# Setup of a conditioned residual block with an LSTM: weight chunks loaded in 32-row transfers, early ScalarE work ahead of its load issues, a changed queue order, setup loops written out

## Chip, core and metric

The kernel runs on one core of a Trainium2 chip. The metric is device time in microseconds (us) of one launch.

## What is computed

x has shape (8, 512, 512) (B, T, D), all in float32. The first part is a low-rank conditioned MLP with a residual. The second is an LSTM over the 512 time steps, also with a residual.

```python
c = layernorm(cond) * ln_gamma + ln_beta
h = gelu(c @ W1 + bias1)
w = h @ W2 + bias2                       # W2: 512 x 16384, 33.5 MB
a1, b1, a2, b2 = [t.reshape(B, D, 8) for t in split(w, 4)]
u = einsum('btd,bdr->btr', x, a2)
mid = gelu(x @ base_down + einsum('btr,blr->btl', u, b2))
v = einsum('blr,btl->btr', b1, mid)
x1 = 2*x + mid @ base_up.T + einsum('bkr,btr->btk', a1, v)
# LSTM: for t in 0..511:  a = x1[:, t] @ Wx + b + h @ Wh ; gates ; next c, h ; out[:, t] = x1[:, t] + h
```

Wx and Wh are 512 x 2048, W1, base_up and base_down 512 x 512. The first hidden state of the LSTM is cond itself.

## The kernel before

The program is written out engine by engine, each engine in its own order, with semaphores between them. It has two parts: a setup, and then 512 time steps written out one after another (`step`). Each step waits for the one before through the hidden state, and the preparation of the next block of 16 time steps is cut into slots (`prep`) laid between them. This change touches only the setup.

The setup does the following.

- SyncE (its queue is SP) loads cond, the small vectors, W1 (`w1_sb`, tile `pool_region`), the first block of x (`load_x(0)`, 16 transfers) and then W2 in 16 transfers of 2 MB (tile `w_sb`). W2 comes in four rounds of four column blocks `dc`; the rounds are the four factors, in the order a2, b2, a1, b1. There are four buffers, one for each dc. So the loads of a round wait until TensorE has multiplied the block of the round before: `sp.wait_ge(ada_mm[dc], ...)`.
- ScalarE's queue (ACT) loads the constants, base_up, then the chunks of Wh, base_down and Wx. A chunk `k` of Wh or Wx is 128 rows of 2048 numbers. For a fold of the hidden state its rows are gathered as four groups of 32, by this view, whose first dimension is the group j:

```python
def rows_of_chunk(w, k):
    return w.rearrange("(j k u) g -> k j u g", k=KC, u=GROUP)[k]
```

- There are two staging buffers for the chunks (`stages`, tile `xw`). Each Wh chunk is halved and cast by ScalarE (L342, L344, L346) and its rests are taken by GpSimd (L304, L307), which splits it into three bfloat16 parts. ScalarE then issues the load of a later chunk into the buffer that was freed (L351 to L355). Each Wx chunk is folded by four ScalarE copies (L363), after which the load of chunk k+2 is issued (L367).
- ScalarE also takes the square root of the layer norm (L324), the Gelu of the hidden layer (L329, `hid_t`) and the Gelu of mid for the first block (`gelu_slot(0)`, L334), which stands in its program ahead of the work on the last Wh chunk.
- TensorE turns cond, multiplies by W1 (L404), turns base_up (L415), then for each round does `ada_matrix(r)`: 16 matmuls per block dc against `hid_t` (L434), each block followed by a turn (L445) which VectorE copies out (L659, L667). Between rounds 1 and 2 stands the first block's mid and most of x1; after round 3 come v, the rest of x1, and the products of x1 with Wx (L502), which need all Wx chunks folded (`wx_folded`). Then the first time step begins (L522).

Of the kernel before, what the change touches and what calls it, by code (L numbers as in the profile page):

```python
# [57 lines left out]
def folded(ap):  # L58

    return ap.rearrange("p (j k u) -> p k j u", j=NG, u=GROUP)  # L60


def by_fold(ap):

    return ap.rearrange("p (k j u) -> p k j u", j=NG, u=GROUP)


def cond_residual_lstm(nc, x, cond, base_up, base_down, ln_gamma, ln_beta, w1, bias1, w2, bias2,
# [15 lines left out]
    with ExitStack() as ctx:  # L84
# [144 lines left out]

            return ap.rearrange("p (a k u) -> p k a u", k=KC, u=GROUP)  # L230

        def rows_of_chunk(w, k):

            return w.rearrange("(j k u) g -> k j u g", k=KC, u=GROUP)[k]

        block = ctx.enter_context(nc.Block())

# [1 line left out]
        @block.sync  # L239
        def _(sp):  # L240
            sp.dma_start(cond_sb[:], cond).then_inc(cond_loaded, 16)
            row = 0
            for src in (ln_gamma, ln_beta, bias1):
                sp.dma_start(vec_rows[row:row + KC], src.rearrange("(c p) -> c p", p=P)).then_inc(small_loaded, 16)
                row += KC
            for g in range(GATES):
                src = bias_g[g * D:g * D + D].rearrange("(j k u) -> k j u", k=KC, u=GROUP)
                sp.dma_start(vec_rows[row:row + KC], src).then_inc(small_loaded, 16)
                row += KC
            QT = GROUP // B  # L250

            def parts(dram, tile, n):

                for j in range(NG):
                    rows = dram[:, bass.ds(n * BT, BT), P * j:P * j + P].rearrange("b (a t) d -> t b a d", t=QT)
                    for t in range(QT):
                        lo = GROUP * j + B * t
                        yield rows[t], tile[lo:lo + B].rearrange("p (a d) -> p a d", d=P)

            def load_x(n):  # L260
                for src, dst in parts(x, x_sb, n):
                    sp.dma_start(dst, src).then_inc(x_loaded, 16)

            def store_y(n):
                sp.wait_ge(y_turned, n * 16 + 16)
                for dst, src in parts(out, y_sb, n):
                    sp.dma_start(dst, src).then_inc(y_stored, 16)

            sp.dma_start(w1_sb, w1.rearrange("(k p) l -> p k l", p=P)).then_inc(w1_loaded, 16)
            load_x(0)  # L270
            w2_view = w2.rearrange("(k p) o -> p k o", p=P)
            COLS = D * R // KC

            def load_w2(dc, q):
                sp.dma_start(w2_sb[dc][:], w2_view[:, :, bass.ds(q * (D * R) + dc * COLS, COLS)]).then_inc(w2_loaded[dc], 16)

            for dc in range(KC):
                load_w2(dc, 2)
            for dc in range(KC):
                sp.wait_ge(ada_mm[dc], 1)  # L280
                load_w2(dc, 3)
            with sp.Fori(0, 2) as q:
                for dc in range(KC):
                    sp.wait_ge(ada_mm[dc], q + 2)
                    load_w2(dc, q)

            sp.wait_ge(x_turned, 16)
            load_x(1)
            for n in range(1, NB - 1):
                sp.wait_ge(x_turned, n * 16 + 16)  # L290
                load_x(n + 1)
                store_y(n - 1)
            store_y(NB - 2)
            store_y(NB - 1)
            sp.wait_ge(y_stored, NB * 16 * NDMA)
# [15 lines left out]
        def _(act):  # L311
# [2 lines left out]
            act.dma_start(pick[:], pick_in).then_inc(consts_loaded, 16)  # L314
            act.dma_start(mask[:], mask_in).then_inc(consts_loaded, 16)
            act.dma_start(bias2_sb[:], bias2.rearrange("(q c p r) -> p q c r", q=4, c=KC, r=R)).then_inc(consts_loaded, 16)
            act.dma_start(up_raw, base_up.rearrange("(k p) l -> p k l", p=P)).then_inc(up_loaded, 16)
            for k in range(2):
                act.dma_start(stages[k], rows_of_chunk(wh, k)).then_inc(wh_loaded[k], 16)
            for k in range(KC):  # L320
                act.dma_start(down_sb[:, k], rows_of_chunk(base_down, k)).then_inc(down_loaded, 16)

            act.wait_ge(ln_var, 1)
            nc.scalar.activation(stat[:, 3:4], stat[:, 2:3], ACT.Sqrt).then_inc(ln_root, 1)  # L324
            act.wait_ge(vecs_ready, 1)
# [2 lines left out]
            for l in range(KC):  # L328
                nc.scalar.activation(hid_t[:, l, 0:B], ps_prep[0][:, l * B:l * B + B], ACT.Gelu,  # L329
                                     bias=bias1_t[:, l:l + 1]).then_inc(hid_ready, 1)  # L330

            def gelu_slot(m16):
                act.wait_ge(prep_mm, m16 + MID_SLOT + 1)
# [3 lines left out]
            for k in range(KC):  # L337
                if k == KC - 1:
                    gelu_slot(0)
                st = stages[k % 2]  # L340
                act.wait_ge(wh_loaded[k % 2], 16 * (k // 2) + 16)
                nc.scalar.mul(st[:, 0:SIG], st[:, 0:SIG], 0.5).then_inc(wh_halved, 1)  # L342
                act.wait_ge(wh_halved, k + 1)
                nc.scalar.copy(wh_parts[:, 0, k], st).then_inc(wh_part1, 1)  # L344
                act.wait_ge(wh_rest1, k + 1)
                nc.scalar.copy(wh_parts[:, 1, k], st).then_inc(wh_part2, 1)  # L346
                if k >= 1:
                    act.wait_ge(wh_split, k)
                    nxt = k + 1
                    if nxt < KC:  # L350
                        act.dma_start(stages[nxt % 2], rows_of_chunk(wh, nxt)).then_inc(wh_loaded[nxt % 2], 16)  # L351
                    else:
                        act.dma_start(stages[0], rows_of_chunk(wx, 0)).then_inc(wx_loaded[0], 16)
            act.wait_ge(wh_split, KC)
            act.dma_start(stages[1], rows_of_chunk(wx, 1)).then_inc(wx_loaded[1], 16)  # L355

            act.wait_ge(up_turned, KC)
            for k in range(KC):
                st = stages[k % 2]
                act.wait_ge(wx_loaded[k % 2], 16 * (k // 2) + 16)  # L360
                for g in range(GATES):
                    cols = slice(g * D, g * D + D)
                    nc.scalar.mul(by_fold(wx_sb[:, k, cols]), folded(st[:, cols]),  # L363
                                  2.0 if g == GATES - 1 else 1.0).then_inc(wx_folded, 1)
                if k + 2 < KC:
                    act.wait_ge(wx_folded, GATES * (k + 1))
                    act.dma_start(st, rows_of_chunk(wx, k + 2)).then_inc(wx_loaded[k % 2], 16)  # L367

            def step(t, s, prepare):
                for nh in pair:  # L370
# [14 lines left out]
        def _(pe):  # L385
# [19 lines left out]
                                 start=(k == 0), stop=(k == KC - 1))  # L405
            last.then_inc(hid_mm, 1)

            pe.wait_ge(up_loaded, 16)
            pe.wait_ge(vecs_ready, 1)
            for l in range(KC):  # L410
                bank = (ps_prep[1], ps_y)[l % 2]
                if l >= 2:
                    pe.wait_ge(up_ready, l - 1)
                for k in range(KC):
                    last = turn(bank[:, k * P:k * P + P], up_raw[:, k, l * P:l * P + P], ident[:])  # L415
                last.then_inc(up_turned, 1)

            def before(sems, r, dc):  # L420

                if dc >= 2:
# [16 lines left out]
            def ada_turn(r, dc):  # L439

                pe.wait_ge(ada_rows[dc], r + 1)
                before(ada_taken, r, dc)
                bank = (ps_turn, ps_prep[0])[dc % 2]
                for i in range(RG):
                    last = nc_mm(bank[:, i * NG * B:(i + 1) * NG * B], ada_row[dc % 2][:, i * P:i * P + P], pick[:],  # L445
                                 start=True, stop=True)
                last.then_inc(ada_turned[dc], 1)

            def ada_matrix(r):
                ada_products(r, 0)  # L450
                for dc in range(1, KC):
                    ada_products(r, dc)
                    ada_turn(r, dc - 1)
                ada_turn(r, KC - 1)

            def turn_rows(q, bank, rounds):

# [86 lines left out]
                    keep_warm()  # L544

            pe.wait_ge(hid_ready, KC)
            ada_matrix(0)
            ada_matrix(1)
            pe.wait_ge(up_ready, KC)
            turn_rows(2, ps_rec[0], 1)  # L550
# [5 lines left out]

            pe.wait_ge(a2_ready, 1)
            pe.wait_ge(rows_ready, 2)
            pe.wait_ge(down_loaded, 16 * KC)
            for k in range(MID_SLOT + 1):  # L560
                prep(0, k, 0, first_banks)
            pe.wait_ge(prep_taken, TAKEN["mid"])
# [1 line left out]
            for l in range(KC):  # L564
                for c in range(KC):
                    low_rank_matmul(l * (KC + 1) + c, *x1_args)
            with pe.Fori(2, 4) as r:
                ada_matrix(r)
            turn_rows(0, ps_prep[1], 4)
            for c in range(KC):  # L570
# [15 lines left out]
        def _(dve):  # L586
# [49 lines left out]
            for nh in pair:  # L636
# [2 lines left out]
                tt(rest1[nh], h2[nh], h2_hi[nh], ALU.subtract).then_inc(h_rest[nh], 1)  # L639
                dve.wait_ge(h_rest[nh], 1)  # L640
                tt(rest2[nh], rest1[nh], rest1_hi[nh], ALU.subtract).then_inc(h_ready[nh], 1)

            for l in range(KC):
                dve.wait_ge(up_turned, l + 1)
                nc.vector.tensor_copy(by_fold(up_t[:, l]), folded((ps_prep[1], ps_y)[l % 2][:])).then_inc(up_ready, 1)


            ts(gate_bias[:, :, GATES - 1], gate_bias[:, :, GATES - 1], 2.0, None, ALU.mult).then_inc(bias_doubled, 1)
            dve.wait_ge(bias_doubled, 1)
# [119 lines left out]
                    prep(t - s + BT, s, 1 - par)  # L769

            ada_matrix(0, 2)
            ada_matrix(1, 3)
            dve.wait_ge(rows_turned, 1)
            nc.vector.tensor_copy(by_fold(a2_t), folded(ps_rec[0][0:BR, :])).then_inc(rows_ready, 1)
# [4 lines left out]
            nc.vector.tensor_copy(ada[:, 2].rearrange("p c r -> p (c r)"), ps_rec[1][:, 0:KC * BR]).then_inc(a2_ready, 1)  # L779
            for k in range(MID_SLOT + 1):  # L780
                prep(0, k, 0, first_banks)
            with dve.Fori(0, 2) as q:
                ada_matrix(q + 2, q)
            dve.wait_ge(rows_turned, 3)
            nc.vector.tensor_copy(by_fold(a1_t[0:BR]), folded(ps_prep[1][0:BR, :])).then_inc(rows_ready, 1)
# [44 lines left out]
```

## Time and profile before

| | |
|---|---|
| median of 3 runs | 2776.48 us (2765.38 to 2777.44) |
| time of the profiled execution | 2777.22 us |
| its span | 2775.3 us |
| first recurrent matmul (end of setup) | 269.78 us |
| PE busy, whole span | 88% |
| DVE / ACT busy, whole span | 72% / 19% |
| granted TensorE clock | 0.80 in setup, 1.00 behind it |

The span is the time on the core from the first instruction to the last. The page cuts it into 40 slices of 69.4 us, so the setup is the first four slices. A busy share of the whole span says little of the setup: there PE is busy 113.6 of 269.8 us.

### The profile page before, as it was taken

The page shows a single profiled execution, that of the slowest core. Times are in us where ns is not written, and L with a number is a line of the kernel's source. Part 1 is how long each engine was busy: PE and PEld are TensorE (multiplying, and loading weights), DVE is VectorE, ACT ScalarE, POOL GpSimd, SP SyncE. Part 2 cuts the span into 40 slices and gives each one's busy share as a digit, 9 for nine tenths or more (in the row PEclk, how much of TensorE's full clock was granted, in tenths as well). Part 3 has the DMA queues.
Part 4 walks back from the last instruction along what each step waited for, and adds up shares of the span by engine and source line. Part 5 has one row for each costly group of instructions (what it writes and reads, how often), then busy time and mean ns, then how long its engine had stood idle before and what let it go on. Part 6 is the DMA issues. An engine that isn't in the chain of part 4 may idle for free. (4 is left out here: it accounts for less than half of the span.)

```text
span 2775.3 us, 125811 instructions
## 1 busy us (share of the span) xinstructions
PE 2448.1 (88%) x57089; PEld 2117.6 (76%) x57089; DVE 1992.0 (72%) x8168; ACT 532.2 (19%) x2115; POOL 33.7 (1%) x12
## 2 busy tenths in 40 slices
PE   2445999999999999999999999999999999999996
PEld 1124888888888888888888888888888888888885
DVE  1101777777777777777777777777777777777776
ACT  0111221122211221122212221122112221122111
POOL 0310000000000000000000000000000000000000
PEclk9777999999999999999999999999999999999999
DMA  7861000000000000000000000000000000000000
GB/s 186 244 180 56 3 11 11 11 11 11 11 6 8 11 11 11 11 11 11 11 6 8 11 11 11 11 11 11 11 6 7 11 11 11 11 11 11 7 6 7
DMA packets 55135, 70.14 MB, mean 25 GB/s; under 512 B 10868, under 2 KB 43840, under 8 KB 53576
## 3 DMA queue, kind: packets, MB, share of 16 engines
q1 hardware_dynamic: 50056, 51.44, 7.0%
q10 hardware_dynamic: 4544, 10.67, 1.4%
q8 instruction: 445, 7.29, 1.1%
q14 instruction: 90, 0.74, 0.1%
HBM read 53.69 MB, written 8.39 MB: 22 GB/s over the span
## 5 line engine op out<-in xcount | busy, mean ns | idle before, releaser
L522 PE MATMUL ps_rec<-wh_parts,h_sb 128*32 128x256 bf16 x49152 | 1446.1, 274 | 160.1 <-DVE h_sb L745 152.5
L522 PEld LDWEIGHTS ps_rec<-wh_parts,h_sb 128*32 128x32 bf16 x49152 | 1224.1, 97 | 335.5 <-DVE h_sb L745 257.5
L714 DVE STREAM_TRANSPOSE xw<-ps_rec 128x256 f32<-128x256 f32 x1024 | 453.7, 443 | 283.7 <-PE ps_rec L522 283.7
L720 DVE TENSOR_REDUCE w_sb<-xw 128x64 f32<-128x256 f32 x1024 | 610.9, 597 | 17.6
L372 ACT ACTIVATE gates<-w_sb 128x64 f32<-128x64 f32 x1024 | 262.4, 256 | 1542.6 <-DVE w_sb L720 1542.6
L502 PE MATMUL ps_prep<-pool_region,wx_sb 128*128 128x128 f32 x4096 | 531.9, 282 | 0.9 <-DVE pool_region L699 0.9
L502 PEld LDWEIGHTS ps_prep<-pool_region,wx_sb 128*128 128x128 f32 x4096 | 478.4, 191 | 60.3 <-issue 60.0
L375 ACT ACTIVATE w_sb<-gates 128x16 f32<-128x16 f32 x1024 | 221.0, 216 | 478.7 <-DVE gates L731 478.7
L736 DVE SCALAR_TENSOR_TENSOR h_sb<-gates,w_sb 128x16 f32<-128x16 f32 x1024 | 174.6, 170 | 144.2 <-ACT w_sb L375 144.2
L726 DVE SCALAR_TENSOR_TENSOR w_sb<-gates 128x32 f32<-128x32 f32 x1024 | 196.9, 192 | 16.0
L741 DVE TENSOR_TENSOR h_sb<-h_sb 128x16 f32<-128x16 f32 x1024 | 178.9, 175 | 35.1
L731 DVE SCALAR_TENSOR_TENSOR gates<-w_sb 128x16 f32<-128x16 f32 x1024 | 179.5, 175 | 17.4
L745 DVE TENSOR_TENSOR h_sb<-h_sb 128x16 f32<-128x16 f32 x1024 | 175.7, 172 | 17.6
L473 PE MATMUL ps_y<-pool_region,down_sb 128*128 128x128 f32 x1024 | 152.3, 282 | 0.0
L434 PE MATMUL ps_ada<-w_sb,hid_t 128*32 128x256 f32 x512 | 62.1, 640 | 99.4 <-DMA w_sb<-in_L_cond_W_dram 99.4
L473 PEld LDWEIGHTS ps_y<-pool_region,down_sb 128*128 128x128 f32 x1024 | 129.9, 192 | 13.1 <-issue 13.1
L473 PE MATMUL ps_turn<-pool_region,up_t 128*128 128x128 f32 x992 | 139.2, 278 | 0.0
L473 PEld LDWEIGHTS ps_turn<-pool_region,up_t 128*128 128x128 f32 x992 | 123.0, 192 | 6.6 <-issue 6.6
L659 DVE COPY ada_row<-ps_ada 128x256 f32<-128x256 f32 x16 | 6.8, 425 | 164.9 <-PE ps_ada L434 164.9
L434 PEld LDWEIGHTS ps_ada<-w_sb,hid_t 128*32 128x32 f32 x512 | 18.4, 137 | 133.3 <-DMA w_sb<-in_L_cond_W_dram 104.6
L707 DVE TENSOR_TENSOR xw<-ps_prep,vecs_t 128x256 f32<-128x256 f32 x256 | 107.0, 418 | 12.3 <-PE ps_prep L502 12.3
L764 DVE SCALAR_TENSOR_TENSOR w_sb<-h_sb,pool_region 128x32 f32<-128x32 f32 x512 | 94.4, 184 | 0.0
(96 smaller groups left out, 594.4 us busy)
## 6 DMA issues: line engine op xcount, KB each, us to landing
w_sb<-in_L_cond_W_dram SPq DMA_DIRECT2D x16, 2048.0 KB, 43.6
x_sb<-in_x_dram SPq DMA_DIRECT2D x512, 16.0 KB
out_dram<-w_sb SPq DMA_DIRECT2D x512, 16.0 KB
xw<-in_L_cond_Wh_dram ACTq DMA_DIRECT2D x4, 1024.0 KB
xw<-in_L_cond_Wx_dram ACTq DMA_DIRECT2D x4, 1024.0 KB
wx_sb<-in_L_cond_base_up_dram ACTq DMA_DIRECT2D x1, 1024.0 KB, 8.6
pool_region<-in_L_cond_W_dram SPq DMA_DIRECT2D x1, 1024.0 KB, 13.2
down_sb<-in_L_cond_base_down_dram ACTq DMA_DIRECT2D x4, 256.0 KB
```

The source lines that it names most:

```text
L372: nc.scalar.activation(gates[nh][:, 0:GATES * HG], inputs[nh], ACT.Tanh, scale=0.5).then_inc(gates_done[nh], 1)
L375: nc.scalar.activation(tanh_c[nh], gates[nh][:, GATES * HG:], ACT.Tanh, scale=0.5).then_inc(tanh_c_done[nh], 1)
L473: return nc_mm(dst, weights[:, c, cols], rhs[:, c], start=(c == 0 and not (together and l)), stop=False)
L502: last = nc_mm(ps_prep[piece % 2][:, h * TOK:h * TOK + TOK], wx_sb[:, c, col:col + P], x1_t[par][:, c], start=(c == 0), stop=(c == KC - 1))
L522: last = nc_mm(ps_rec[nh][GROUP * j:GROUP * j + GROUP, 0:GATES * HU], h_bits[:, c, :, 1], rhs[:, :, u0:u0 + HU], start=(first and w == 0), ...
L714: nc.vector.transpose(dst, ps_rec[nh][:, 0:GATES * HU]).then_inc(turn_done[nh], 1)
L720: nc.vector.tensor_reduce(inputs[nh], src, AX.X, ALU.add).then_inc(inputs_done[nh], 1)
L726: stt(prods[nh], g[:, 0:2 * HG], 1.0, g[:, 3 * HG:5 * HG], ALU.add, ALU.mult).then_inc(prods_done[nh], 1)
L731: stt(gates[nh][:, 4 * HG:], prods[nh][:, HG:], 0.5, prods[nh][:, 0:HG], ALU.mult, ALU.add).then_inc(c_done[nh], 1)
L736: stt(h2[nh], by_chunk(gates[nh][:, 2 * HG:3 * HG]), 1.0, by_chunk(tanh_c[nh]), ALU.add, ALU.mult).then_inc(h_full[nh], 1)
L741: tt(rest1[nh], h2[nh], h2_hi[nh], ALU.subtract).then_inc(h_rest[nh], 1)
L745: tt(rest2[nh], rest1[nh], rest1_hi[nh], ALU.subtract).then_inc(h_ready[nh], 1)
```

## The change

1. A chunk of Wh or Wx is loaded by `load_chunk`: four transfers of 32 rows each (256 KB) in place of one of 128 rows (1 MB). base_down is also loaded in four transfers, but each now fills 32 partitions with all four k instead of 128 partitions with one k. The waits count 16 per transfer, four times as many.
2. On ScalarE, the square root and the Gelu of the hidden layer stand ahead of the issues of base_up, Wh chunks 0 and 1 and base_down.
3. On SP, W1 is issued second, and the first block of x after the four W2 blocks of round 0 rather than ahead of them.
4. TensorE's turn of base_up and VectorE's copies of it stand behind round 0 of `ada_matrix` instead of ahead of it. A wait for `h_full[1]` is added ahead of round 0.
5. The loops over the last two rounds are written out on SP, PE and DVE.

```diff
-        def rows_of_chunk(w, k):
-            return w.rearrange("(j k u) g -> k j u g", k=KC, u=GROUP)[k]
+        def load_chunk(queue, tile, w, k, loaded):
+            for j in range(NG):
+                lo = (j * KC + k) * GROUP
+                queue.dma_start(tile[GROUP * j:GROUP * j + GROUP], w[lo:lo + GROUP]).then_inc(loaded, 16)
@@ sync
             sp.dma_start(cond_sb[:], cond).then_inc(cond_loaded, 16)
+            sp.dma_start(w1_sb, w1.rearrange("(k p) l -> p k l", p=P)).then_inc(w1_loaded, 16)
...
-            sp.dma_start(w1_sb, w1.rearrange("(k p) l -> p k l", p=P)).then_inc(w1_loaded, 16)
-            load_x(0)
             for dc in range(KC):
                 load_w2(dc, 2)
+            load_x(0)
...
-            with sp.Fori(0, 2) as q:
+            for q in range(2):
@@ scalar
-            act.dma_start(up_raw, base_up.rearrange("(k p) l -> p k l", p=P)).then_inc(up_loaded, 16)
-            for k in range(2):
-                act.dma_start(stages[k], rows_of_chunk(wh, k)).then_inc(wh_loaded[k], 16)
-            for k in range(KC):
-                act.dma_start(down_sb[:, k], rows_of_chunk(base_down, k)).then_inc(down_loaded, 16)
             act.wait_ge(ln_var, 1)
...
+            act.dma_start(up_raw, base_up.rearrange("(k p) l -> p k l", p=P)).then_inc(up_loaded, 16)
+            for k in range(2):
+                load_chunk(act, stages[k], wh, k, wh_loaded[k])
+            for j in range(NG):
+                act.dma_start(down_sb[GROUP * j:GROUP * j + GROUP],
+                              base_down[P * j:P * j + P].rearrange("(k u) l -> u k l", u=GROUP)).then_inc(down_loaded, 16)
...
-                act.wait_ge(wh_loaded[k % 2], 16 * (k // 2) + 16)
+                act.wait_ge(wh_loaded[k % 2], 16 * NG * (k // 2 + 1))
...
-                        act.dma_start(stages[nxt % 2], rows_of_chunk(wh, nxt)).then_inc(wh_loaded[nxt % 2], 16)
+                        load_chunk(act, stages[nxt % 2], wh, nxt, wh_loaded[nxt % 2])
...
-                    act.dma_start(st, rows_of_chunk(wx, k + 2)).then_inc(wx_loaded[k % 2], 16)
+                    load_chunk(act, st, wx, k + 2, wx_loaded[k % 2])
@@ tensor
             pe.wait_ge(hid_ready, KC)
+            pe.wait_ge(h_full[1], 1)
             ada_matrix(0)
+            turn_up()
             ada_matrix(1)
...
-            with pe.Fori(2, 4) as r:
+            for r in range(2, 4):
                 ada_matrix(r)
@@ vector
             ada_matrix(0, 2)
+            for l in range(KC):
+                dve.wait_ge(up_turned, l + 1)
+                nc.vector.tensor_copy(by_fold(up_t[:, l]), folded((ps_prep[1], ps_y)[l % 2][:])).then_inc(up_ready, 1)
             ada_matrix(1, 3)
```

ScalarE from the constants to the first work on Wh. `wx_sb` holds base_up as it comes in, `xw` are the staging buffers, `stat` the layer norm's numbers. Before:

```order
L316 DMA bias_sb<-in_L_cond_bias_dram 128x16x8
L317 DMA wx_sb<-in_L_cond_base_up_dram 128x4x512
L319 DMA xw<-in_L_cond_Wh_dram 128x1x2048 x2
L321 DMA down_sb<-in_L_cond_base_down_dram 128x1x512 x4
L324 ACT_TABLE_LOAD
L324 ACTIVATE stat<-stat 8x1 [waits ln_var]
L329 ACT_TABLE_LOAD [waits cleared,hid_mm]
L329 ACTIVATE hid_t<-ps_prep,vecs_t 128x8 [waits vecs_ready]
L329 ACTIVATE hid_t<-ps_prep,vecs_t 128x8 x3
L342 ACTIVATE xw<-xw 128x1536 [waits wh_loaded0]
```

And the same stretch with the change:

```order
L318 DMA bias_sb<-in_L_cond_bias_dram 128x16x8
L320 ACT_TABLE_LOAD
L320 ACTIVATE stat<-stat 8x1 [waits ln_var]
L325 ACT_TABLE_LOAD [waits cleared,hid_mm]
L325 ACTIVATE hid_t<-ps_prep,vecs_t 128x8 [waits vecs_ready]
L325 ACTIVATE hid_t<-ps_prep,vecs_t 128x8 x3
L328 DMA wx_sb<-in_L_cond_base_up_dram 128x4x512
L236 DMA xw<-in_L_cond_Wh_dram 32x2048 x8
L332 DMA down_sb<-in_L_cond_base_down_dram 32x4x512 x4
L345 ACTIVATE xw<-xw 128x1536 [waits wh_loaded0]
```

The seven load issues moved behind the hidden layer's Gelu and became thirteen.

SP's queue at the start. `pool_region` is W1's tile here and `w_sb` are the W2 buffers. Before:

```order
L241 DMA cond_sb<-in_cond_dram 8x512
L244 DMA vec_rows<-in_L_cond_ln_gamma_dram 4x128
L244 DMA vec_rows<-in_L_cond_ln_beta_dram 4x128
L244 DMA vec_rows<-in_L_cond_bias_dram 4x128
L248 DMA vec_rows<-in_L_cond_b_dram 4x4x32 x4
L269 DMA pool_region<-in_L_cond_W_dram 128x4x512
L262 DMA x_sb<-in_x_dram 8x4x128 x16
L275 DMA w_sb<-in_L_cond_W_dram 128x4x1024 x4
```

And with the change:

```order
L243 DMA cond_sb<-in_cond_dram 8x512
L244 DMA pool_region<-in_L_cond_W_dram 128x4x512
L247 DMA vec_rows<-in_L_cond_ln_gamma_dram 4x128
L247 DMA vec_rows<-in_L_cond_ln_beta_dram 4x128
L247 DMA vec_rows<-in_L_cond_bias_dram 4x128
L251 DMA vec_rows<-in_L_cond_b_dram 4x4x32 x4
L276 DMA w_sb<-in_L_cond_W_dram 128x4x1024 x4
L265 DMA x_sb<-in_x_dram 8x4x128 x16
```

W1 moved up past seven small transfers, and the four W2 blocks past the sixteen of x.

## Rows read from the trace of the kernel before

**Rows 1.** The page: span, and the DMA engines' busy tenths in 40 slices

```profile
span 2775.3 us, 125811 instructions
...
DMA  7861000000000000000000000000000000000000
```

**Rows 2.** Windows, setup and rest; last three columns PE clock, DMA share, GB/s

```profile
0.00:269.80 269.80, 113.63 (x877) 66.64 (x878) 28.17 (x83) 33.77 (x36) 33.74 (x12) 0.80 0.61 170
269.80:2775.30 2505.50, 2334.50 (x56217) 2050.94 (x56216) 1963.82 (x8085) 498.44 (x2079) 0.00 (x0) 1.00 0.04 10
```

**Rows 3.** Waits up to 270 us: total, times, longest

```profile
PE ps_ada L434 <- DMA w_sb<-in_L_cond_W_dram: 99.4, 15, 17.7
ACT wx_sb L363 <- DMA xw<-in_L_cond_Wx_dram: 78.7, 4, 28.6
```

**Rows 4.** Windows of single stretches of the setup, same columns as Rows 2

```profile
7.00:11.00 4.00, 0.00 (x0) 0.00 (x0) 0.00 (x0) 0.00 (x0) 0.00 (x0) 1.00 1.04 391
...
71.00:81.00 10.00, 5.73 (x55) 2.01 (x44) 0.65 (x2) 5.02 (x3) 8.19 (x2) 0.83 1.02 355
...
96.00:104.00 8.00, 1.12 (x12) 0.55 (x16) 0.00 (x0) 0.00 (x0) 0.00 (x0) 0.50 1.01 214
...
158.00:162.00 4.00, 3.48 (x36) 1.25 (x32) 0.65 (x2) 1.58 (x1) 2.35 (x1) 1.00 1.04 410
163.00:170.00 7.00, 2.48 (x24) 0.85 (x16) 0.65 (x2) 0.00 (x0) 0.86 (x1) 0.92 1.03 245
206.00:240.00 34.00, 10.05 (x86) 3.48 (x78) 1.19 (x4) 4.37 (x8) 0.00 (x0) 0.60 0.28 100
```

**Rows 5.** DMA issues by tile, from the page

```profile
w_sb<-in_L_cond_W_dram SPq DMA_DIRECT2D x16, 2048.0 KB, 43.6
...
xw<-in_L_cond_Wh_dram ACTq DMA_DIRECT2D x4, 1024.0 KB
xw<-in_L_cond_Wx_dram ACTq DMA_DIRECT2D x4, 1024.0 KB
wx_sb<-in_L_cond_base_up_dram ACTq DMA_DIRECT2D x1, 1024.0 KB, 8.6
...
down_sb<-in_L_cond_base_down_dram ACTq DMA_DIRECT2D x4, 256.0 KB
```

**Rows 6.** Timeline, 3 to 64 us: start, duration, engine, line

```profile
4.14 10.80 SPq L262 DMA_DIRECT2D x_sb<-in_x_dram  x16
...
5.72 43.72 ACTq L321 DMA_DIRECT2D down_sb<-in_L_cond_base_down_dram  x4
5.88 0.14 DVE L610 TENSOR_SCALAR stat<-stat 8x1 f32<-8x1 f32 x1
...
50.76 0.20 ACT L324 ACTIVATE stat<-stat 8x1 f32<-8x1 f32 x1
...
62.44 0.74 ACT L329 ACTIVATE hid_t<-ps_prep,vecs_t 128x8 f32<-128x8 f32 x4
```

**Rows 7.** Timeline, PE around round 1's end and the setup's end

```profile
130.66 3.89 PE L434 MATMUL ps_ada<-w_sb,hid_t 128*32 128x256 f32 x32 [7.68 <-DMA w_sb<-in_L_cond_W_dram]
...
151.21 3.87 PE L434 MATMUL ps_ada<-w_sb,hid_t 128*32 128x256 f32 x32 [1.06 <-DMA w_sb<-in_L_cond_W_dram]
...
245.29 3.90 PE L434 MATMUL ps_ada<-w_sb,hid_t 128*32 128x256 f32 x32 [4.53 <-DMA w_sb<-in_L_cond_W_dram]
...
254.88 14.98 PE L502 MATMUL ps_prep<-pool_region,wx_sb 128*128 128x128 f32 x128 [0.87 <-DVE pool_region L699]
269.78 2.48 PE L522 MATMUL ps_rec<-wh_parts,h_sb 128*32 128x256 bf16 x84
```

**Rows 8.** Timeline, ScalarE and its queue on chunks of Wh and Wx

```profile
81.10 0.54 ACTq L351 DMA_DIRECT2D xw<-in_L_cond_Wh_dram  x1
110.42 1.48 ACT L342 ACTIVATE xw<-xw 128x1536 f32<-128x1536 f32 x1 [27.43 <-DMA xw<-in_L_cond_Wh_dram]
...
244.82 2.19 ACT L363 ACTIVATE wx_sb<-xw 128x512 f32<-128x512 f32 x4 [14.95 <-DMA xw<-in_L_cond_Wx_dram]
```

More of the change, by code:

```diff
@@ L350, in _ @@
                     if nxt < KC:
-                        act.dma_start(stages[nxt % 2], rows_of_chunk(wh, nxt)).then_inc(wh_loaded[nxt % 2], 16)
+                        load_chunk(act, stages[nxt % 2], wh, nxt, wh_loaded[nxt % 2])
                     else:
-                        act.dma_start(stages[0], rows_of_chunk(wx, 0)).then_inc(wx_loaded[0], 16)
+                        load_chunk(act, stages[0], wx, 0, wx_loaded[0])
             act.wait_ge(wh_split, KC)
-            act.dma_start(stages[1], rows_of_chunk(wx, 1)).then_inc(wx_loaded[1], 16)
+            load_chunk(act, stages[1], wx, 1, wx_loaded[1])
             act.wait_ge(up_turned, KC)
@@ L359, in _ @@
                 st = stages[k % 2]
-                act.wait_ge(wx_loaded[k % 2], 16 * (k // 2) + 16)
+                act.wait_ge(wx_loaded[k % 2], 16 * NG * (k // 2 + 1))
                 for g in range(GATES):
@@ L406, in _ @@
             last.then_inc(hid_mm, 1)
[L408 to L416, printed above, removed]
             def before(sems, r, dc):
@@ L454, in ada_matrix, with turn_up @@
                 ada_turn(r, KC - 1)
+            def turn_up():
+                pe.wait_ge(up_loaded, 16)
+                pe.wait_ge(vecs_ready, 1)
+                for l in range(KC):
+                    bank = (ps_prep[1], ps_y)[l % 2]
+                    if l >= 2:
+                        pe.wait_ge(up_ready, l - 1)
+                    for k in range(KC):
+                        last = turn(bank[:, k * P:k * P + P], up_raw[:, k, l * P:l * P + P], ident[:])
+                    last.then_inc(up_turned, 1)
             def turn_rows(q, bank, rounds):
@@ L558, in _ @@
             pe.wait_ge(rows_ready, 2)
-            pe.wait_ge(down_loaded, 16 * KC)
+            pe.wait_ge(down_loaded, 16 * NG)
             for k in range(MID_SLOT + 1):
@@ L641, in _ @@
                 tt(rest2[nh], rest1[nh], rest1_hi[nh], ALU.subtract).then_inc(h_ready[nh], 1)
-            for l in range(KC):
-                dve.wait_ge(up_turned, l + 1)
-                nc.vector.tensor_copy(by_fold(up_t[:, l]), folded((ps_prep[1], ps_y)[l % 2][:])).then_inc(up_ready, 1)
             ts(gate_bias[:, :, GATES - 1], gate_bias[:, :, GATES - 1], 2.0, None, ALU.mult).then_inc(bias_doubled, 1)
@@ L771, in _ @@
             ada_matrix(0, 2)
+            for l in range(KC):
+                dve.wait_ge(up_turned, l + 1)
+                nc.vector.tensor_copy(by_fold(up_t[:, l]), folded((ps_prep[1], ps_y)[l % 2][:])).then_inc(up_ready, 1)
             ada_matrix(1, 3)
@@ L781, in _ @@
                 prep(0, k, 0, first_banks)
-            with dve.Fori(0, 2) as q:
+            for q in range(2):
                 ada_matrix(q + 2, q)
```

## The prediction

> **What bounds the kernel now.** I read the page first. The DMA engines work only in the first four of its 40 slices and then fall to almost nothing [rows 1], so a change to loads can act only there. The windows put the border at 269.8 us, where the first recurrent matmul starts, and show what is left behind it: 2505.5 us with a DMA share of 0.04 and a full clock [rows 2, 7]. None of those instructions is touched, so I carry them over unchanged. The question is only when the first recurrent matmul starts.
>
> Next come the waits inside the setup. TensorE waits 15 times for W2 blocks, 99.4 us in all, and ScalarE waits 78.7 us for chunks of Wx [rows 3]. PE is busy 113.6 of 269.8 us. So the setup is bound by data coming in, not by an engine.
>
> Then the rate at which data comes in. Over the whole setup it is 170 GB/s, at a DMA share of 0.61 [rows 2], which is 45.9 MB. The single stretches say why it is so low; there are three kinds [rows 4]:
> - Share 0.28 and 100 GB/s, for 34 us from 206 to 240 us. Only Wx chunks are in flight. 0.28 is about 4 of 16 engines, each at 25 GB/s. A chunk's transfer has the group j, of size 4, as its first dimension.
> - Share 1.0 and 214 or 245 GB/s (96 to 104, 163 to 170 us). A chunk is in flight on ScalarE's queue, and W2 on SP's. All engines are busy, but slow.
> - Share 1.0 and 355 or 410 GB/s (71 to 81, 158 to 162 us), with W2 alone. From 7 to 11 us it is 391 GB/s, with W1 on one queue and base_up on the other, both with 128 as the first dimension.
>
> A W2 block is also spread over all 16 engines, and lands only when its share on the four loaded engines is through. That is why TensorE waits for W2 although twelve engines stand idle. Four engines carry a quarter of each chunk and a sixteenth of everything else.
>
> The ends of the chain: the last W2 block is there at 245.3 us. From its products to the first recurrent matmul it takes 269.78 - 245.29 = 24.5 us, 15.0 of them the products with Wx [rows 7]. The last fold of Wx ends at 247.0 us [rows 8], 7.9 us before it is needed.
>
> **The change, part by part.**
>
> *Four transfers of 32 rows.* The first dimension is now 32, not 4. No row shows a transfer of 32. The nearest are those of 128, which use all engines, and that of 4, which uses a quarter. I take all 16. The first rule of the Trainium skill that bears on it (page "DMA: Bandwidth & Descriptors", section "Why a DMA increments its semaphore by 16 and not by 1") says that a transfer runs on the largest number of engines up to 16 that divides the slowest dimension of both sides; that would be 16 for 32 rows, and 4 for the chunks, with which the share of 0.28 agrees.
>
> What the rate then is beside W2, no row shows. It lies between 214 (what a chunk beside W2 moves now) and 391 GB/s (two queues, both on all engines) [rows 4]. I take the middle, 302. For W2 alone I weight 355 over 10 us and 410 over 4 us: 371.
>
> *ScalarE's early work first.* Now ScalarE stands in its four base_down issues for 43.7 us, so the square root runs at 50.76 us though its input is ready at 6.0 us. The hidden Gelu ends at 63.18 us, 12.4 us behind the square root [rows 6]. With no issues ahead of it the square root runs at 6.0, and the hidden vector is ready at 6.0 + 12.4 = 18.4 us. W1 comes first on SP, so it will be there. The price is that base_up and the Wh chunks start 14 us later. In these 14 us SP has 8.4 MB of W2 queued (four blocks of 2 MB), which is 23 us at 371 GB/s. So the engines are not idle and the cost is nothing. If that cover were gone, it would be 14 us.
>
> *x behind W2.* The sixteen x issues take 10.8 us ahead of the first W2 block now [rows 6]. Afterwards W2 starts at about 4 us. x is needed first between rounds 1 and 2, tens of us later: nothing.
>
> *Issues.* A chunk costs four issues in place of one, at 0.54 us [rows 8]. That is 1.6 us more on ScalarE's queue for each of eight chunks, mostly while it would wait for a load anyway. If all of the five loads that follow one another paid it, it were 8 us, but that chain has slack (below).
>
> *base_up turned behind round 0, loops written out.* The same work in another place, while TensorE waits for W2. The loops held only a handful of register instructions. Nothing, up to 1 us either way.
>
> **The sum.** ScalarE's queue loads 4 + 4 chunks, base_up and base_down, 10 x 1024 KB = 10.5 MB [rows 5]. As much of SP's goes beside it: 21.0 MB at 302 GB/s is 70 us. The rest, 45.9 - 21.0 = 24.9 MB, at 371 is 67 us. Does it flow without a gap? A W2 load waits for the block of the round before. TensorE's longest absence, from the end of round 1's products at 134.55 to round 2 at 151.21, is 16.7 us [rows 7]. Four queued blocks cover 23 us. I put down 5 us for gaps and landings. So the last W2 block is there at 4 + 70 + 67 + 5 = 146 us, and the first recurrent matmul starts at 146 + 24.5 = 170.5 us instead of 269.8. The gain is 99 us. 2777.2 - 99 = 2678 us against the profiled execution's own time; its time is 0.7 above the median of the runs shown, so 2677.
>
> The chain of chunks must not be later. Before, from the first work on Wh at 63.2 to the last fold at 247.0 there are 184 us, with four loads in a row in it (Wh2, Wh3, Wx1, Wx3) at about 29 us each, as from 81.1 to 110.4 [rows 6, 8]. So 68 us are work and the wait for mid. Afterwards it is 18.4, five loads and 68. A load of 1.05 MB at half of 302 is 7 us: 18.4 + 35 + 68 = 121 us, well ahead of 155.5 (170.5 less the 15.0), where it is needed.
>
> **The rivals.**
>
> *Mixed stretches stay slow.* The mixed rate stays at 230, the mean of 214 and 245, because what slows them is where a chunk is written and not how many engines carry it. Then 91 us in place of 70: first recurrent matmul at 191.5, gain 78, 2698 us. For it: with a chunk in flight all 16 engines are busy and move little more than half, which four loaded engines alone don't explain. Against it: 391 GB/s with two queues. The Trainium skill (page "SBUF - State Buffer", section "Door 1: The DMA port swizzle") says that 32 neighbouring partitions reach only 8 of the 16 ports, with 189 GB/s measured for 1 MiB, and that two transfers to different ports still go one after the other; it speaks for this case, and no row here shows a 32-row transfer.
>
> *All of it is slow.* 230 GB/s throughout, W2 alone too, if its queue never runs clear of the chunks: 45.9 MB in 200 us, first recurrent matmul at 233, gain 37, 2740 us. Against it: 355 to 410 whenever W2 is alone.
>
> *Transfers cease to bound.* At 391 to 410 throughout, 115 us, the first recurrent matmul comes at 148, gain 121, 2655 us. Much less can't be: 18.4 us, sixteen products at 3.89, the 16.7 and 20.6 behind the last products make 118 us without any turn.
>
> *Still four engines.* If 32 rows don't spread, the loaded engines carry 9.4/4 + 36.5/16 = 4.6 MB as before. At their 19 GB/s of before (4.6 MB in 241 us) nothing is won. At 25 the end is at 219, gain 50. The middle is 2752 us, with a part in "no change".
>
> *Slower.* The thirteen transfers of 32 rows run one behind another on a single engine each, 25 GB/s, so that a chunk takes 42 us and the chain of chunks decides: 18.4 + 5 x 42 + 68 + 15 = 311 us, 42 later than now, 2818 us. It decides from 34 us a chunk (36.5 for more than 0.5%). Nothing in the trace speaks for it but that no 32-row transfer is seen.
>
> **How the numbers follow.** Chances: forecast 0.52, mixed slow 0.22, all slow 0.08, no longer bound 0.10, four engines 0.05, slower 0.03. The likeliest case has its own range: mixed at 391 gives 154 and 2661 us, mixed at 214 gives 198 and 2706. The first two rivals reach to 2740 and the third to 2655; a range from 2652 to 2735 holds all of the first, the second and the fourth and some of "all slow". Half a per cent, 14 us, is about what a measurement of this kernel can tell from no change. All but the last two cases are faster by more; of "four engines" 0.03 fall within it. Faster 0.94, same 0.03, slower 0.03.
>
> **What the profile would show.** Right: the square root at about 6 us and the hidden Gelu's end near 18; no stretch with share 0.25; mixed stretches near 300 GB/s; mean rate of the setup above 250; the last W2 products near 146 and the first recurrent matmul near 170; 2505 us from there to the end. Wrong: stretches of 0.25 share (four engines); rates of 230 wherever a 32-row chunk is in flight (mixed slow); ScalarE folding Wx last and TensorE waiting for it (chain of chunks); gaps with idle DMA engines (TensorE or an issue held back the queue), which would cost what they last; or a second part that isn't 2505 us.

## The result and the profile after

The changed kernel takes 2678.47 us (median of 4 runs, 2677.72 to 2678.53) against 2774.64 for the kernel before: a ratio of 0.9662, 95% interval 0.9638 to 0.9686. The profiled execution took 2678.44 us. The forecast was 2677.

The page of the changed kernel, the lines that answer to [rows 1] and [rows 5]. The DMA engines are through in two slices of 66.9 us instead of four, and W2 lands in 26.7 us (median) instead of 43.6:

```profile
span 2676.6 us, 125786 instructions
...
DMA  9910000000000000000000000000000000000000
GB/s 305 317 71 6 8 11 11 11 11 11 8 7 11 11 11 11 11 7 7 11 11 11 11 11 7 7 11 11 11 11 11 8 6 11 11 11 11 7 7 6
...
w_sb<-in_L_cond_W_dram SPq DMA_DIRECT2D x16, 2048.0 KB, 26.7
...
xw<-in_L_cond_Wh_dram ACTq DMA_DIRECT2D x16, 256.0 KB, 12.4
xw<-in_L_cond_Wx_dram ACTq DMA_DIRECT2D x16, 256.0 KB, 10.3
```

Windows of the same kernel (last three columns: PE clock, DMA share, GB/s), to be read beside [rows 2] and [rows 4]:

```profile
0.00:171.00 171.00, 109.55 (x873) 63.15 (x873) 28.03 (x83) 33.77 (x36) 33.32 (x12) 0.87 0.86 269
171.00:2676.60 2505.60, 2333.73 (x56218) 2049.15 (x56216) 1962.62 (x8085) 498.50 (x2079) 0.00 (x0) 1.00 0.04 10
...
14.00:29.00 15.00, 12.84 (x95) 7.10 (x99) 1.07 (x3) 2.02 (x5) 0.00 (x0) 1.00 1.03 418
...
61.00:68.00 7.00, 4.43 (x36) 1.71 (x36) 0.51 (x2) 0.00 (x0) 1.98 (x1) 0.76 0.99 224
70.00:80.00 10.00, 7.32 (x64) 2.70 (x68) 0.65 (x2) 4.68 (x3) 5.10 (x2) 0.83 1.02 421
81.00:88.00 7.00, 5.73 (x46) 4.89 (x46) 3.36 (x8) 0.00 (x0) 2.27 (x1) 1.00 1.03 238
...
106.00:134.00 28.00, 10.55 (x88) 3.98 (x80) 1.95 (x6) 6.56 (x12) 0.00 (x0) 0.72 1.02 261
...
30.00:50.00 20.00, 10.15 (x80) 5.10 (x72) 4.09 (x9) 6.59 (x4) 5.29 (x2) 0.83 1.05 218
```

The second part is 2505.6 us against 2505.5: the whole gain lies in the setup. No stretch has a share near 0.25 while there is work. But there are two rates: 418 to 421 GB/s where W2 is alone (70 to 80 us) or has only base_up beside it (14 to 29 us), and 218 to 261 in the four stretches with a 32-row transfer in flight, though all engines are busy in both.

The timeline of the changed kernel, the rows that answer to [rows 6] and [rows 7]:

```profile
6.04 0.20 ACT L320 ACTIVATE stat<-stat 8x1 f32<-8x1 f32 x1 [1.89 <-DVE stat L615]
...
19.85 0.28 ACT L325 ACTIVATE hid_t<-ps_prep,vecs_t 128x8 f32<-128x8 f32 x1
...
77.13 3.87 PE L425 MATMUL ps_ada<-w_sb,hid_t 128*32 128x256 f32 x32 [0.44 <-DMA w_sb<-in_L_cond_W_dram]
...
95.20 7.56 PE L425 MATMUL ps_ada<-w_sb,hid_t 128*32 128x256 f32 x64
...
146.78 3.87 PE L425 MATMUL ps_ada<-w_sb,hid_t 128*32 128x256 f32 x32 [1.15 <-DMA w_sb<-in_L_cond_W_dram]
...
156.20 14.98 PE L505 MATMUL ps_prep<-pool_region,wx_sb 128*128 128x128 f32 x128 [0.87 <-DVE pool_region L699]
171.11 1.17 PE L525 MATMUL ps_rec<-wh_parts,h_sb 128*32 128x256 bf16 x35
```

The last W2 products start at 146.8 us and the first recurrent matmul at 171.1, where 146 and 170.5 were forecast.

### The profile page after: what moved, and what is told of

Same layout as the page of the kernel before. It is cut to its first block and busy times, and to the rows that moved or that the text cites. A ratio compares the mean times of both kernels' runs of the same rounds, so it can differ in the third digit from the quotient of the medians.

```text
span 2676.6 us, 125786 instructions
## 1 busy us (share of the span) xinstructions
PE 2443.3 (91%) x57089; PEld 2112.3 (79%) x57089; DVE 1990.6 (74%) x8168; ACT 532.3 (20%) x2115; POOL 33.3 (1%) x12
## 3 DMA queue, kind: packets, MB, share of 16 engines
q8 instruction: 446, 7.31, 1.1%
## 5 line engine op out<-in xcount | busy, mean ns | idle before, releaser
L736 DVE SCALAR_TENSOR_TENSOR h_sb<-gates,w_sb 128x16 f32<-128x16 f32 x1024 | 173.5, 169 | 144.1 <-ACT w_sb L378 144.1
## 6 DMA issues: line engine op xcount, KB each, us to landing
w_sb<-in_L_cond_W_dram SPq DMA_DIRECT2D x16, 2048.0 KB, 26.7
```

What stands on the lines that cost most here:

```text
L736: stt(h2[nh], by_chunk(gates[nh][:, 2 * HG:3 * HG]), 1.0, by_chunk(tanh_c[nh]), ALU.add, ALU.mult).then_inc(h_full[nh], 1)
```

## The experiments

Each run is compared with the kernel before, on the same chip; ratios have their 95% interval. "First" is the start of the first recurrent matmul in the profiled execution, 171.1 us in the changed kernel and 269.8 before. That execution is not always near its median: with four engines it took 2766.5 us, 10.7 more, and in the combined version 2680.9, the slowest of five.

| run | median us | ratio to before | first |
|---|---|---|---|
| four engines | 2755.79 | 0.9931 (0.9914 to 0.9948) | 258.8 |
| only chunks | 2681.28 | 0.9666 (0.9636 to 0.9696) | 173.2 |
| 128 neighbouring rows | 2659.38 | 0.9586 (0.9556 to 0.9616) | 153.0 |
| 512 columns each | 2656.54 | 0.9574 (0.9543 to 0.9605) | 149.9 |
| order 0, 2, 1, 3 | 2677.62 | 0.9653 (0.9629 to 0.9676) | 170.3 |
| issues first | 2684.85 | 0.9680 (0.9656 to 0.9704) | 177.8 |
| x late | 2678.06 | 0.9658 (0.9634 to 0.9682) | 171.0 |
| two queues | 2676.71 | 0.9656 (0.9631 to 0.9681) | 169.3 |
| x first | 2680.75 | 0.9666 (0.9642 to 0.9690) | 173.9 |
| loops kept | 2679.40 | 0.9660 (0.9636 to 0.9685) | 170.9 |
| all 128 neighbouring rows | 2654.44 | 0.9574 (0.9550 to 0.9598) | 146.4 |
| combined | 2677.35 | 0.9653 (0.9628 to 0.9677) | 173.5 |

**What was won: the chunks' spread.**

```diff
 # four engines: the changed kernel, but Wh, Wx (and base_down likewise)
+            queue.dma_start(tile, w.rearrange("(j k u) g -> k j u g", k=KC, u=GROUP)[k]).then_inc(loaded, 16)
```

> The changed kernel with the chunks of Wh and Wx and base_down loaded as before (first dimension 4), everything else of the change kept. If the spread over the engines is what was won: four engines again carry a quarter of the chunks and a sixteenth of the rest, 4.6 MB at about 19 GB/s, and only the earlier start of W2 (about 10 us) is kept. First recurrent matmul at 245 to 262 us, 2755 to 2770 us in all, stretches of DMA share 0.27 at 100 GB/s back. Rival, the early work of ScalarE and the queue order are what was won: first recurrent matmul below 215 us, 2725 us or less.

```diff
 # only chunks: the kernel before, but
-                act.dma_start(stages[k], rows_of_chunk(wh, k)).then_inc(wh_loaded[k], 16)
+                load_chunk(act, stages[k], wh, k, wh_loaded[k])      # Wx and base_down likewise
```

> The kernel before with only the chunk loads and base_down changed to 32-row transfers. If the spread is what was won: most of the 96 us, first recurrent matmul at 172 to 190 us, 2680 to 2697 us; what is missing is the 10 us by which the x issues delay W2, less what the earlier start of the chunks gives back. Rival (ScalarE's early work and the order matter as much): 2725 us or more, because ScalarE again stands in its issues.

With four engines again, 2755.8 us: 20.7 of the 98 us are kept. A window late in its setup:

```profile
186.00:228.00 42.00, 12.58 (x96) 6.71 (x96) 3.18 (x8) 6.14 (x12) 0.00 (x0) 0.62 0.26 89
```

The share of 0.26 is back and stands for 42 us. The last W2 products start at 209.1 us here, 36 us earlier than before, but most of that is lost again, since TensorE then waits for the last fold of Wx:

```profile
209.13 3.89 PE L423 MATMUL ps_ada<-w_sb,hid_t 128*32 128x256 f32 x32 [13.43 <-DMA w_sb<-in_L_cond_W_dram]
...
241.24 17.64 PE L503 MATMUL ps_prep<-pool_region,wx_sb 128*128 128x128 f32 x128 [23.54 <-ACT wx_sb L364]
```

So with four engines the chain of chunks ends last, and no longer W2. The chunks' transfers alone, with everything else as before, give 2681.3 us, all but 3 us of the gain. The two add up to more than the whole (20.7 + 95.2). The other parts of the change, taken together, help while four engines carry the chunks, and are worth only about 3 us once these are spread.

**Why a 32-row transfer slows what is beside it.**

```diff
 # 128 neighbouring rows, one transfer
+            queue.dma_start(tile, w[P * k:P * k + P]).then_inc(loaded, 16)
 # 512 columns each, four transfers
+                cols = slice(D * j, D * j + D)
+                queue.dma_start(tile[:, cols], w[P * k:P * k + P, cols]).then_inc(loaded, 16)
 # all 128 neighbouring rows: as the first, and for base_down
+                act.dma_start(down_sb[:, k], base_down[P * k:P * k + P]).then_inc(down_loaded, 16)
```

> The changed kernel with a chunk of Wh or Wx loaded as one transfer of 128 neighbouring rows into all 128 partitions: the same bytes and the same rows of 8 KB, but other rows of the weights than the fold wants, so the LSTM is computed with permuted weights. Theory ports (a transfer into 32 partitions is limited where it is written, to 218 GB/s, and slows W2 beside it): the stretches at 225 to 260 GB/s (55 us in all) go to 390 or more, except beside base_down, and the first recurrent matmul comes 15 to 24 us earlier, 2654 to 2663 us. Theory rows (rows of 8 KB or the chunks' place in memory are slow beside W2): the rate stays at 225 to 260 and the time within 5 us of 2678.

> The changed kernel with a chunk loaded as four transfers of 256 KB, each of 128 neighbouring rows and 512 columns, so into all 128 partitions; permuted weights again. As many transfers of the same size as in the changed kernel, but spread over all partitions. Theory ports: as fast as one transfer of 128 rows, within 4 us, rate beside W2 at 390 or more. Theory small transfers (four transfers of 256 KB in place of one of 1 MB are what is slow): rate stays at 225 to 260, time within 5 us of 2678.

> As the run with chunks of 128 neighbouring rows, and base_down too in four transfers of 128 neighbouring rows (permuted weights in both). Theory ports: the last slow stretch, 36 to 46 us at 164 to 248 GB/s, goes to about 400, and nothing below 380 GB/s is left until TensorE leaves the W2 queue dry in the stretch of mid; 2 to 5 us less than 2659. If base_down is slow for its rows of 2 KB, the stretch stays at about 200 GB/s and the time at 2659.

All three read other rows of the weights than the fold wants, so they leave out the reference's order of the weights and compute another function. They serve to time the transfers: bytes and engine instructions are those of the changed kernel.

Windows of the run with one transfer of 128 neighbouring rows: Wh chunk 1 and base_down, TensorE's stretch of mid, and the chunks of Wx beside W2:

```profile
36.00:45.00 9.00, 7.20 (x56) 3.81 (x56) 3.45 (x7) 4.72 (x4) 4.56 (x2) 0.89 1.08 183
...
89.00:95.00 6.00, 6.00 (x57) 2.79 (x59) 0.42 (x1) 1.64 (x2) 4.25 (x1) 1.00 0.25 100
96.00:126.00 30.00, 23.36 (x192) 8.66 (x188) 3.24 (x10) 8.77 (x17) 4.24 (x1) 0.90 1.01 409
```

The share of 0.25 from 89 to 95 us has another reason than four engines: TensorE is at mid until 90.3 us, so no W2 buffer is free and little is queued.

The chunks of Wx in the run with 512 columns each:

```profile
96.00:126.00 30.00, 23.97 (x196) 9.07 (x192) 3.89 (x12) 6.14 (x10) 4.24 (x1) 0.94 1.03 396
```

The run with base_down spread too: the same 36 to 45 us as above, then the whole stretch of the Wh chunks and base_down, and what follows:

```profile
36.00:45.00 9.00, 6.12 (x51) 3.26 (x40) 3.45 (x7) 4.78 (x4) 4.39 (x2) 0.96 1.05 335
...
31.00:46.00 15.00, 8.93 (x72) 4.39 (x64) 4.10 (x9) 6.67 (x4) 5.39 (x2) 0.94 1.04 364
46.00:85.00 39.00, 29.99 (x248) 17.16 (x252) 5.09 (x13) 12.95 (x8) 20.96 (x6) 0.89 1.01 417
```

Where the changed kernel moves 261 GB/s, the first two move 409 and 396, with the same bytes, and rows of 8 KB in one and four transfers of 256 KB in the other. So neither the row length nor the number of transfers is the cause. What the fast forms share is that a transfer writes into all 128 partitions, but they also read other rows than the changed kernel. base_down settles that: in both of its forms a transfer reads the same 128 rows of 2 KB, and only the partitions that it fills differ. With base_down on 32 partitions, 36 to 45 us stay at 183 GB/s; on 128 the same 9 us run at 335, and the first recurrent matmul comes 6.6 us earlier again. (Small packets of x are in flight in both.) The cost of the 32-row form in the changed kernel is therefore 171.1 - 146.4 = 24.7 us.

The queues' shares from 34 to 37 us in the changed kernel (q10 is ScalarE's, q1 SP's; packets, MB, share of 16 engines) show the limit of the 32-row form by itself:

```profile
DMA packets 173, 0.65 MB, mean 218 GB/s; under 512 B 50, under 2 KB 96, under 8 KB 96
...
q10 hardware_dynamic: 116, 0.63, 95.6%
q1 hardware_dynamic: 57, 0.02, 5.7%
```

Chunks take 95.6% of the engines and the rate is 218 GB/s, about half of the 421 of W2. The Trainium skill (page "SBUF — State Buffer", section "Door 1: The DMA port swizzle") has 32 partitions on 8 of 16 ports with an asymptote of about 218 GB/s; the trace agrees.

**Can both sides be written at once?** With the weights in the fold's order a chunk can't be one transfer with 128 as its first dimension. Two ways around it:

```diff
 # order 0, 2, 1, 3
+            for j in (0, 2, 1, 3):
 # two queues: ScalarE issues groups 0 and 1, GpSimd
+            pool.wait_ge(hid_ready, KC)
+            for k in range(2):
+                load_chunk(pool, stages[k], wh, k, wh_odd[k], (2, 3))   # later chunks behind wh_split, wx_folded
```

> The changed kernel with the four transfers of a chunk issued in the order of groups 0, 2, 1, 3, so that transfers that follow one another go to partitions on both sides of 64. Theory ports: if the engines drift apart by one transfer, two groups with different write ports are under way together; mixed rate above 280 GB/s in place of 225 to 260 and 5 to 12 us less, 2666 to 2674 us. If all engines keep in step, or partitions are not what limits, nothing changes (within 3 us of 2678).

> The changed kernel with groups 2 and 3 of every chunk issued on GpSimd's queue and groups 0 and 1 on ScalarE's, so that both sides of partition 64 are written at the same time. Theory ports: mixed stretches rise from 225 to 260 to above 300 GB/s, first recurrent matmul 8 to 18 us earlier, 2660 to 2670 us. Theory rows or transfers: no change in the rate, time within 4 us of 2678, or more if GpSimd's own issues cost time on its chain of rests.

The other order changes nothing: 268 GB/s from 105 to 132 us in both. So one queue with another order gives no sign of both sides being written at once. With two queues, from 105 to 131 us:

```profile
105.00:131.00 26.00, 14.71 (x120) 5.43 (x112) 2.60 (x8) 6.57 (x12) 6.29 (x7) 0.80 1.02 291
```

291 against 268 GB/s is 15% of the way to 420, and the first recurrent matmul comes 1.8 us earlier; in the median, 2676.7, that is not told apart from 2678. It missed its expected 8 to 18 us.

**The order on the queues.**

```diff
 # issues first: base_up, Wh 0 and 1, base_down again ahead of L320
 # x first: load_x(0) again ahead of the four load_w2(dc, 2)
 # x late
             for dc in range(KC):
                 sp.wait_ge(ada_mm[dc], 1)
                 load_w2(dc, 3)
+            load_x(0)
 # loops kept
+            with sp.Fori(0, 2) as q:      # PE and DVE likewise
```

> The changed kernel with the issues of base_up, Wh chunks 0 and 1 and base_down back ahead of the square root. In the run with only the chunk loads changed ScalarE was through its issues at 10.5 us, so the hidden vector comes some 5 us later and the chunks 15 us earlier. My theory (the sum of bytes at the rates of their kinds bounds the setup, not their order): within 4 us of 2678. Rival (early hidden vector is worth something of its own): 2683 us or more.

> The changed kernel with the first block of x issued behind round 1 of W2 in place of ahead of it. In the changed kernel these sixteen issues held SP until 31.6 us, 7 us after the first W2 buffer was free, and W2 had almost no share of the engines from 34 to 40 us. Theory bytes: block 0 of round 1 lands some 8 us earlier than 56 us, but the end moves by 3 us at most, since the engines were busy all the time with chunks. Rival, W2's delay is carried to the end: 5 to 8 us less, 2670 to 2673 us.

> The changed kernel with the first block of x again issued ahead of the four W2 blocks of round 0. By the prediction the sixteen issues put W2 off by about 10 us; with ScalarE's loads now behind 19 us nothing fills the engines meanwhile, so that the time lost in the queues between W1 and W2 is carried to the end: 4 to 10 us more, 2682 to 2688 us. Rival (order costs nothing, as it did when x was moved behind round 1): within 3 us of 2678.

> The changed kernel with the last two rounds as loops again on SP, PE and DVE. Forecast was nothing, up to 1 us. Rival: the loops cost a few us, since each load stands behind register work: 2681 us or more.

x late: round 1's first products start at 51.4 us in place of 56.4, and the end stays where it was. The loops: nothing. x first: 2.3 us more, under the 4 I expected, and only 1.4 more than the run with the loops, which was measured beside it. Its DMA share falls to 0.41 from 9 to 12 us, and over the first 30 us it moves 292 GB/s against 351, about 4 us of W2's full rate. Of these 2.8 us are left at the first recurrent matmul.

The issues first broke my expectation: 2684.9 us, 6 to 7 more. Windows of that run, ahead of and behind 102 us:

```profile
90.00:101.00 11.00, 9.04 (x65) 8.43 (x64) 2.27 (x5) 1.78 (x2) 0.00 (x0) 0.84 1.02 416
102.00:108.00 6.00, 6.00 (x56) 3.01 (x58) 0.42 (x1) 1.65 (x2) 4.25 (x1) 1.00 0.09 35
```

Here the last block of round 1 is multiplied at 84.25 us (77.1 in the changed kernel), and then TensorE turns to mid until 103.6. The four W2 blocks of round 2 land meanwhile and the queue runs dry: 6 us at 35 GB/s. In the changed kernel a Wh chunk is in flight at that point (81 to 88 us, 238 GB/s, above), and the engines stay busy until TensorE is back at 95.2. So ScalarE's early work is worth 6 to 7 us in the changed kernel. That it comes from W2 and the chunks sharing the engines at better times is argued and not shown, and how much of it is the dry queue and how much the later end of round 1, this run doesn't separate: it is 7.1 us behind at round 1's end and 6.7 at the first recurrent matmul. Nor do such parts add up: in the run with only the chunks, ScalarE's issues are first as well, and with SP's old order beside them the whole loss is under 3 us.

**A combined version.**

```diff
 # combined: two queues (base_down too) and x late
+            load_down(pool, (2, 3), down_odd)
```

> What the runs point to, with the reference's weights: groups 2 and 3 of the chunks and of base_down on GpSimd's queue, 0 and 1 on ScalarE's, and the first block of x behind round 1 of W2. The stretch from 30 to 50 us at about 200 GB/s should rise to 270 or more: 2670 to 2675 us. If the two sides of 64 partitions don't work at the same time with W2 beside them: 2677, as with the chunks alone.

2677.4 us. The stretch from 30 to 50 us did rise, to 261 GB/s from 218, but round 1's last block is multiplied at 81.0 us, later than the 77.1 of the changed kernel, and that gives it back. Just ahead of it, from 75 to 81 us, the rate is 171 GB/s, and 327 of the 503 packets are under 2 KB. x stands behind this block in SP's queue, and the run with x late alone multiplies it at 75.2, so why it lands so late here stays open. No version with the reference's weights was clearly faster than the changed kernel.

## Why the prediction was right

- *The bound* (four engines carry the chunks): held. Shown by the two runs that take the spread away and that make it alone.
- *The second part unchanged*: 2505.6 against 2505.5 us.
- *The early work*: the square root at 6.04 us as forecast; the hidden vector at 20.1 where 18.4 was forecast, since the small vectors land behind W1 (8.8 us in place of 5.9).
- *The mixed term was mis-sized*, in rate and in bytes. 21.0 MB at 302 GB/s, 70 us, was forecast. The four mixed stretches above are 62 us and, by their rates, 4.36 + 1.57 + 1.67 + 7.31 = 14.9 MB, at 240 GB/s. The mixed rate is near that of the rival "mixed stretches stay slow" (230). The sign that the prediction named for this rival is the one that appeared, and its reason was right too: it matters where a chunk is written. What kept it from costing 21 us more is that less was mixed: the forecast put as much of SP's bytes beside the chunks as ScalarE's, but the chunks take more than half of the engines while in flight (95.6% from 34 to 37 us), and in the four stretches 8.6 MB of ScalarE's queue have only 6.2 of SP's beside them. And base_up, with 128 as its first dimension, goes beside W2 at full rate (418 GB/s to 29 us).
- *The term of W2 alone was mis-sized* the other way: 371 GB/s was taken, 418 to 421 measured. 45.9 - 14.9 = 31.0 MB at 420 is 74 us, where 67 was forecast. The rest is 11 of 146.8 us, where 9 was forecast for start and gaps. It is a remainder, and holds the short mixed ends outside the four stretches too (301 GB/s from 100 to 102 us, 207 from 102 to 104).
- So 62 + 74 = 136 us stand where 70 + 67 = 137 were forecast. A rate too high by a quarter, bytes too many by two fifths and a rate too low by a ninth cancelled. That the total came within 2 us is luck; the bound and the kinds of stretches were right, and their sizes were not.
- *"The cost is nothing" for the order of ScalarE's work* missed: putting the issues back costs 6 to 7 us in the changed kernel. *The x move* was taken as nothing and is worth 1 to 3 us.
- *The end* from the last W2 products to the first recurrent matmul: 24.3 us, 24.5 forecast. The chain of chunks was never late: the last fold of Wx starts at 136.1 us, 15 later than the 121 forecast for the end of that chain, but still 20 ahead of the products with Wx.

## What to carry to other kernels

Look at the DMA share before the rate. When it stands at a quarter, first ask whether work is queued. If it is, look at the first dimension of the transfers in flight: here 4 meant a quarter of the engines, and W2 beside it landed late too. When the share is full and the rate is still half of the best stretch, look at which partitions are written. And it may help to keep another queue's load in flight where the consumer of the main stream goes away; this case suggests that and doesn't show it.

## What the runs showed of the hardware

- All engines busy is not full rate: 218 GB/s into 32 partitions, 418 to 421 into 128, both at share 1.0.
- Small packets got little through beside large ones: from 34 to 37 us SP's queue moved 57 packets and 0.02 MB beside 116 packets and 0.63 MB of ScalarE's. With x behind round 1's W2 blocks instead, the first of these is multiplied 5 us earlier (51.4 against 56.4). x's transfers also write only 8 partitions each; no run separates that from the size of their packets.
- ScalarE's issues of base_down took 43.7 us before and 49.9 with four engines again, but 1.9 us when spread. In that time ScalarE does nothing else. That the four engines' full queues are what holds an issue back is inferred from these times.
